# The pixel table of a bilinear sampler, laid out by columns instead of by rows, with each pixel beside its right neighbour

### What does this kernel compute?

```python
def bilinear_sample(fm, pts):
    x = (pts[..., 0] + 1.0) * 0.5 * (W - 1)
    y = (pts[..., 1] + 1.0) * 0.5 * (H - 1)
    x0 = jnp.clip(jnp.floor(x), 0.0, W - 2); y0 = jnp.clip(jnp.floor(y), 0.0, H - 2)
    wx = jnp.clip(x - x0, 0.0, 1.0);         wy = jnp.clip(y - y0, 0.0, 1.0)
    v00 = gather(y0i, x0i);     v01 = gather(y0i, x0i + 1)
    v10 = gather(y0i + 1, x0i); v11 = gather(y0i + 1, x0i + 1)
    return v00*(1-wx)*(1-wy) + v01*wx*(1-wy) + v10*(1-wx)*wy + v11*wx*wy

q_feat  = bilinear_sample(feature_map, ref)           # 1024 queries of 64 channels
queries = q_feat @ W_q.T
h   = gelu(layer_norm(q_feat @ W_o1 + b_o1, ln_g, ln_b))
off = (h @ W_o2 + b_o2).reshape(B, Nq, 8, 2) * 4.0
sampled = bilinear_sample(feature_map, ref + off * scale)   # 8 points per query
keys, values = sampled @ W_k.T, sampled @ W_v.T
# a softmax over the 8 points of each query gives 1024 tokens; the 128 tokens of txt are appended
h = h + attention(layernorm(h))        # causal, 1152 tokens, one head of 64
h = h + moe(layernorm(h))              # 16 experts, the best 2 of each token
```

### What does the change do?

The table becomes column-major (entry number x * H + y instead of y * W + x), and an entry holds the pixel and its right neighbour. On the partition of column x the tile `rows` now has, for each image row, the pixel of column x and that of column x+1. To get the second, each image row is transposed once more from one column on (127 columns), and copied out by ScalarE on 127 partitions. `rows` has four slots of 4 image rows instead of two of 16 with one carried over, and `write_table` writes each slot as soon as it is full, with 2 KB runs (4 rows x 512 bytes) instead of 512-byte runs. The copy that carried a row over goes. Index and corner weights follow the new layout; the gather still fetches 1 KB. The strings of `TURNS` are new for all five engines.

```diff
-                order += [("rows", (ch, half, g)), ("copy_rows", (ch, half, g))]
+                for d in range(2):
+                    order += [("rows", (ch, half, g, d)), ("copy_rows", (ch, half, g, d))]
+                order += [("table", (4 * ch + 2 * half + g,))]
...
-        rows = sb("rows", [P, 2, 2, CR + 1, C])
+        rows = sb("rows", [P, QUARTERS, 2, RQ, 2, C])
...
-        tab_v = [t.rearrange("(b y x) c -> b y x c", y=H, x=W) for t in tables]
+        tab_v = [t.rearrange("(b x y) c -> x b y c", y=H, x=W) for t in tables]
...
-            def write_table(pair, par, ch):
-
-                sp.wait_ge(*rows_sb.rise(pair, 4 * (ch + 1)))
-                sp.wait_ge(*carry.rise(pair, ch + 1))
...
-                for b in range(2):
-                    src = rows[:, ch % 2, b, first:first + n, :]
-                    src = bass.AP(tensor=src.tensor, offset=src.offset,
-                                  ap=[list(src.ap[0]), [C, n], [1, 2 * C]])
-                    dst = tab_v[par][b, y0:y0 + n].rearrange("y x c -> x y c")
-                    sp.dma_start(dst, src).then_inc(table_in[ch % 2].sem, 16)
+            def write_table(pair, par, q):
+
+                sp.wait_ge(*rows_sb.rise(pair, 2 * (q + 1)))
...
+                sp.dma_start(tab_v[par][:, :, RQ * q:RQ * q + RQ, :].rearrange("x b y c -> x b (y c)"),
+                             rows[:, q % QUARTERS].rearrange("p b y k c -> p b (y k c)")
+                             ).then_inc(table_in[q % QUARTERS].sem, 16)
...
-            def rows_turn(pair, par, ch, half, g):
+            def rows_turn(pair, par, ch, half, g, d):
...
                 for r in range(4):
-                    last = pe.transpose(bank(3, r * P, r * P + P),
-                                        fm[:, half, (4 * g + r) * W:(4 * g + r + 1) * W], ident)
+                    x0 = (4 * g + r) * W
+                    last = pe.transpose(bank(3, r * P, r * P + P)[0:P - d], fm[:, half, x0 + d:x0 + W], ident)
...
+            def copy_rows(pair, par, ch, half, g, d):
+                n, q = 8 * ch + 4 * half + 2 * g + d, 4 * ch + 2 * half + g
+                if d == 0:
+
+                    act.wait_ge(*(table_in[q % QUARTERS].rise(pair, 16 * ch) if ch
+                                  else table_in[q].rise(pair - 1, 16 * NCH)))
+                    if q % QUARTERS == 0:
+                        act.wait_ge(*(qf_ps.rise(pair, ch) if ch else qf_ps.rise(pair - 1, NCH)))
                 act.wait_ge(*rows_ps.rise(pair, n + 1))
-                r0 = 1 + HR * half + 4 * g
-                copy(rows[:, ch % 2, :, r0:r0 + 4, :].rearrange("p b r c -> p r b c"),
-                     bank(3).rearrange("p (r b c) -> p r b c", r=4, b=2)).then_inc(rows_sb.sem, 1)
...
+                copy(rows[0:P - d, q % QUARTERS, :, :, d, :].rearrange("p b r c -> p r b c"),
+                     bank(3)[0:P - d].rearrange("p (r b c) -> p r b c", r=4, b=2)).then_inc(rows_sb.sem, 1)
...
-                step(stt(idf, cb[:, :, 1], float(W), cb[:, :, 0], ALU.mult, ALU.add))
+                step(stt(idf, cb[:, :, 0], float(H), cb[:, :, 1], ALU.mult, ALU.add))
```

More of the change, by code:

```diff
@@ L45 @@
 HR = CR // 2
+QUARTERS, RQ = 4, CR // 4
 NG = 4
@@ L215, in grid_stages @@
             for g in range(2):
-                order += [("rows", (ch, half, g)), ("copy_rows", (ch, half, g))]
+                for d in range(2):
+                    order += [("rows", (ch, half, g, d)), ("copy_rows", (ch, half, g, d))]
+                order += [("table", (4 * ch + 2 * half + g,))]
             if ch < NCH - 1:
                 order += [("load", (2 * ch + 2 + half,))]
-        order += [("table", (ch,)), ("sample", (ch,)), ("feature", (ch,)),
+        order += [("sample", (ch,)), ("feature", (ch,)),
                   ("turn_feature", (ch,)), ("feature_t", (ch,)), ("query", (ch,)), ("copy_query", (ch,))]
@@ L233 @@
     "tensor":
-        "xxtxtkxtkaxgtgaxgkagagxtagxaxgskxgssxqgtgxsaqgsxtgkgsgxqagxqkxgskxgtxgqxasxaxtqgsxtgxaxgkxgtgxtxqsxk"
-        "xsxqgtagsqkaaqgkgssaqtgskqagagqaqaaqtaggkgtgagkgaagtgagkgtgggkgtgkgtgkgggrgtgkgkgagtgaaaatsaksqsaskq"
-        "tsqasaqsskqaqsstaqgtqaskgskaktqssaqtktqaqsakaqaqtqkaaaxkxtxkxtxaxkaaxaxx",
+        "xxtxtkxtkxgaagtxgaagkgtgxagxkgagxgsgxsgtgsxqgsaqxgsqgasgkgxsgxgtgsgxgkgxqgxgagxgtgqxagxtxgkgqxtxsgxt"
+        "gkxaxgtgxqkxsagxtxgqkgqssqagsatgasgksgqgaqgatgqaqgkgaqgagagkgtgggagkgagagtgkgtgagkggggkgtgrgkggtggkg"
@@ L237 @@
+        "gggggggtgagtgagkgagaatsakssqtksqasqaskaqtsskqaqssaaqtksqasqgatqaskqsgsqtkaqktaqtqaxkaxaaxtktxkxaxkaa"
+        "xaxx",
     "scalar":
-        "xxttkaxtagaxkgtagaagaxtggavkxagxsgkxgqtsgqsggvxggsxqkgtkgxxqkgsxxqtgvtgxstxgggxtxkgqqxtsxgkqqgvkstgk"
-        "qqgtgsqgvqkgqqtggkgagaagagtavgaktggkgggvtgakgtgkgvetggggekggtkevgagaagagaakataasvtkqgsqskqssqkqtqstv"
-        "qqtgkksvstqketeeqkqqtvskqqtvqkxkxtkxavtxaaakaavxxa",
+        "xxttkxaatgkxagataavgagggktxaggxgagkgxgssgqxtgsqgggvgxgkgxggqsggxgsgxgtgqgxtkgxqtgvxgxtgkqsgtxxkgqgxt"
@@ L241 @@
+        "xkgsgqvqtgkgstggqgkqggsqvgqgqtggqkgggagkggagatgagavagkgtkgvgggkgtgggtagkeeevggkgggggggtgggavgtgagkga"
+        "agtgakgaaaavtskqssqkqsgtsqktkqsvqqesqtvqqksgeqtekqtskkvqtqtxvkxqtktxakxvaaakaavxxa",
     "vector":
-        "wawaaaaawaaxaaaaaaawvxvwwvvxwavvvvavvavvxaaawaxaaavvvvvvwwxaavvaaavxvwvwxawwxaavxvvavvaaaavvvaaaaavv"
-        "vvvwaawvvaavaaaaaaaaaaaaaaavvveeewvvwveevvvveeeeeevvavwaaaeaaaaaaaaveeeeeawevaeeeeeeevvveravvvvvvvaa"
-        "wawvavrrrrraaavvaaaraaaaarrvrrrevwggggggwggggggvggevvvgegaegevvggggggeegeaeeveeeeeeeaavvvagaavaeavaa"
@@ L245 @@
-        "waaawgagavvwvaavavavvavvgwvegagwggeeeeeeeeeeeevgvvavgvvaavawveaagvvavvvvvvavvvaaaaaawavavavawaxaaaaa"
-        "avvvvxvvvvvvvvaaaaaavaaxaaaavaaa",
+        "waawaaaaaxaawaaaaaawvvvvvwvwxvxaaavvavxvaaaavaawwwxvvavxaawvvvvvaxwavwvxwvaawxvaxavvvvaavvvaavwwaaaa"
+        "aavvvvvwvaavaaaaaaaaaaaaaaaaweeeevvvveevveeeeeevvvveeevvveeeeevvvaaaaaaaveeeeeaaavvawevvarwrrrrrrwrr"
+        "rrarvvaavvveaevvaaaawaaavaaaaaaaewvwveeeeveeeeeevgggggvvgggggggggeeevwvegggggaggggeevaavgvveaaaaeeea"
+        "aegavavvgeavaeawavavwaaeeeavgvvvavavaawvawvavagagvvgvgavgagvwgvgvvvvvvvaevvaveevwaawaaaxaaaaaaaaaaav"
@@ L247 @@
+        "vvvvvxvvvvvvvvaaaaaaavaxaaaavaaa",
     "gpsimd":
-        "pppppppffffffffffffffffffpffffffffffffffffppffpccccccccccccccccccccccccccccccccccccppppp",
+        "pppppppffffffffffffffffffpfffffpfffffffffffffpcccccccccccccccccccccccccccpcccccccccppppp",
     "sync":
-        "gxggxxxggxxxgggxxxxxxgxxxggxxggghggggggggggexhxxxxxexx",
+        "gggxxxgghgxgxggxggxgxgggxxggxxxxgxggxxxgggggggggggggggggggggggghgggegxxxxxxexx",
 }
@@ L471, in build @@
         fm_in = [sig(f"fm_in{n}", 16 * NCH) for n in range(2)]
[L472 to L475, removed]
+        rows_ps = sig("rows_ps", 8 * NCH, 16)
+        rows_sb = sig("rows_sb", 8 * NCH)
+        table_in = [sig(f"table_in{n}", 16 * NCH, 16) for n in range(QUARTERS)]
         qf_ps, qf_sb = sig("qf_ps", NCH, 16), sig("qf_sb", NCH)
@@ L531, in build @@
         stored = sig("stored", 32, 48)
-        spare_rows = sig("spare_rows", 0)
         experts_in = sig("experts_in", 0)
@@ L634, in load_rows @@
                 if hc >= 2:
-                    sp.wait_ge(*rows_ps.rise(pair, 2 * (hc - 1)))
+                    sp.wait_ge(*rows_ps.rise(pair, 4 * (hc - 1)))
                 else:
-                    sp.wait_ge(*rows_ps.rise(pair - 1, 4 * NCH - 2 * (1 - hc)))
+                    sp.wait_ge(*rows_ps.rise(pair - 1, 8 * NCH - 4 * (1 - hc)))
                 sp.dma_start(fm[:, hc % 2, :], x_v[pair.times(1), :, hc, :]).then_inc(fm_in[hc % 2].sem, 16)
-            def write_table(pair, par, ch):
-                sp.wait_ge(*rows_sb.rise(pair, 4 * (ch + 1)))
-                sp.wait_ge(*carry.rise(pair, ch + 1))
-                if ch == 0:
+            def write_table(pair, par, q):
+                sp.wait_ge(*rows_sb.rise(pair, 2 * (q + 1)))
+                if q == 0:
                     for n in range(2):
                         sp.wait_ge(*wcorn[n].rise(pair - 2, 2 * QT_N))
-                n = CR if ch else CR - 1
-                first = 0 if ch else 1
-                y0 = ch * CR + first - 1
-                for b in range(2):
-                    src = rows[:, ch % 2, b, first:first + n, :]
-                    src = bass.AP(tensor=src.tensor, offset=src.offset,
-                                  ap=[list(src.ap[0]), [C, n], [1, 2 * C]])
-                    dst = tab_v[par][b, y0:y0 + n].rearrange("y x c -> x y c")
-                    sp.dma_start(dst, src).then_inc(table_in[ch % 2].sem, 16)
+                sp.dma_start(tab_v[par][:, :, RQ * q:RQ * q + RQ, :].rearrange("x b y c -> x b (y c)"),
+                             rows[:, q % QUARTERS].rearrange("p b y k c -> p b (y k c)")
+                             ).then_inc(table_in[q % QUARTERS].sem, 16)
             def text(pair, par, b):
@@ L690, in expert_store @@
```

(52 more changed lines are left out.)

### What did one profiled run look like?

How to read it: one execution, slowest core, us unless ns; L and a number is a source line. 1 busy time by engine, 2 the same in 40 slices (tenths; PEclk the granted TensorE clock), 3 DMA queues, 4 the chain that set the end, 5 groups by cost and what they waited for, 6 DMA issues and landing times.

```text
span 7146.9 us, 79914 instructions
## 1 busy us (share of the span) xinstructions
PE 4124.8 (58%) x24896; PEld 3511.8 (49%) x24896; DVE 2992.4 (42%) x9660; ACT 2183.2 (31%) x5266; POOL 3161.0 (44%) x3217
## 2 busy tenths in 40 slices
PE   3655655656466565655656556564655756546453
PEld 2544644545455454644545445453544646445342
DVE  1444444353443434435353443534435344444332
ACT  1333332333233232323333323332333323322221
POOL 2444454444534445344444544445354454444423
PEclk9777776777667677767767767776776777667575
DMA  6654452535435253452535425363352534522122
GB/s 190 204 141 134 140 149 81 165 94 170 118 106 165 78 171 114 129 148 78 177 89 155 138 88 161 93 181 108 117 164 70 167 109 147 144 74 78 40 65 69
DMA packets 922747, 894.63 MB, mean 125 GB/s; under 512 B 123866, under 2 KB 804442, under 8 KB 922200
## 3 DMA queue, kind: packets, MB, share of 16 engines
q1 hardware_dynamic: 785800, 577.28, 27.8%
q0 software_dynamic: 136528, 312.25, 15.1%
HBM read 562.75 MB, written 328.03 MB: 125 GB/s over the span
## 4 chain that ended last, share of the span: by engine, by line
PE 32%; another core or an unknown queue 30%; issue 14%; DVE 11%; ACT 10%; SPq 2%; POOL 1%; DMA 1%; DVEq 0%; ACTq 0%; POOLq 0%
PE ps L846 4%; PE ps L860 4%; PE ps L791 3%; PE ps L921 3%; PE ps L997 3%; PE ps L989 3%; PE ps L943 2%; ACT xm L1093 2%; ACT rows L1013 1%; PE ps L933 1%; DVE prod L1193 1%; PE ps L981 1%; ACT kv_sb L1013 1%; PE ps L802 1%
## 5 line engine op out<-in xcount | busy, mean ns | idle before, releaser
L737 POOL DMA_INDIRECT gath<-table,idx x2048 | 2009.2, 981 | 3125.7 <-DVE prod L1193 1649.5
L860 PE MATMUL ps<-w_kv,samp_t 128*128 128x128 f32 x4096 | 708.5, 329 | 111.7 <-issue 58.6
L846 PE MATMUL ps<-const,prod 128*128 128x128 f32 x4096 | 671.7, 319 | 165.6 <-issue 107.9
L1193 DVE TENSOR_TENSOR prod<-gath,corner_w 128x1024 f32<-128x1024 f32 x512 | 622.0, 1218 | 332.6 <-remote 224.8
L753 POOL DMA_INDIRECT xs_d<-xm,row x576 | 586.0, 1017 | 392.6 <-ACT xm L1093 175.5
L769 POOL DMA_INDIRECT ya<-ys_d,row x576 | 556.3, 966 | 449.4 <-DMA ys_d<-yx 243.1
L860 PEld LDWEIGHTS ps<-w_kv,samp_t 128*128 128x128 f32 x4096 | 658.7, 241 | 173.6 <-issue 144.3
L791 PE MATMUL ps<-const,fm 128*128 128x128 f32 x2048 | 407.6, 334 | 547.3 <-issue 295.3
L943 PE MATMUL ps<-v_sb,probs_t 128*128 128x64 f32 x2880 | 433.8, 298 | 463.7 <-ACT probs_t L1013 281.5
L846 PEld LDWEIGHTS ps<-const,prod 128*128 128x128 f32 x4096 | 589.4, 169 | 198.7 <-issue 183.1
L943 PEld LDWEIGHTS ps<-v_sb,probs_t 128*128 128x128 f32 x2880 | 416.5, 218 | 518.6 <-ACT probs_t L1013 346.0
(11 more groups left out here) (162 smaller groups left out, 6471.5 us busy)
## 6 DMA issues: line engine op xcount, KB each, us to landing
table<-rows SPq DMA_DIRECT2D x224, 1024.0 KB
fm<-in_x SPq DMA_DIRECT2D x256, 512.0 KB
wx<-w_d SPq DMA_DIRECT2D x832, 128.0 KB
gath<-table,idx POOLq DMA_INDIRECT x2048
table<-rows SPq DMA_DIRECT2D x32, 960.0 KB
xg<-xs_d SPq DMA_DIRECT2D x208, 130.0 KB
ys_d<-yx SPq DMA_DIRECT2D x208, 128.0 KB
xs_d<-xm,row POOLq DMA_INDIRECT x576
```

Of the source, the lines that this page charges most:

```text
L737: pool.indirect_dma_start(out=gath[:, n % NG, p, :], out_offset=None, in_=tables[par], in_offset=bass.IndirectOffsetOnAxis(ap=idx[:, par, ...
L846: last = pe.matmul(bank(0, p * P, p * P + P), prod[h][:, (p * 2 + dx) * P:(p * 2 + dx + 1) * P], ident, is_transpose=True, start=(dx == 0) ...
L860: last = pe.matmul(bank(1, p * P, p * P + P), samp_t[n % 2][:, (4 * h + p) * P:(4 * h + p + 1) * P], w_kv[:], start=True, stop=True)
L1193: return dve.tensor_tensor(o, a, b, op)
```

### How fast was the old version?

| | us |
|---|---|
| median of 3 runs | 7125.17 |
| lowest and highest | 7122.57, 7137.66 |
| profiled execution | 7148.76 |
| its span | 7146.9 |

### Did it help?

Slower: a run takes 5.2% more time than it did.

| | before | changed |
|---|---|---|
| median us | 7128.35 (10 runs) | 7500.64 (9 runs) |
| lowest to highest | 7120.79 to 7153.37 | 7472.12 to 7559.86 |
| profiled execution | 7148.76 | 7470.96 |
| its span | 7146.9 | 7469.1 |
| ratio, 95% interval | | 1.0525 (1.0497 to 1.0553) |

What follows compares the result with a forecast made beforehand. No engine was taken to bound the kernel by its total; TensorE held 32% of the chain of waits. The sum was 7,125 + 200 - 100, about 7,225 us, with 8 chances in 10 for 7,000 to 7,420 us.

Steps and rivals of the forecast that it cites:

- TensorE's new transposes cost half of their 408 us, 200 us: TensorE's fixed order: new transposes delay what follows; with 32% to 46% of the span resting on it, 200 us slower.
- ScalarE is off the chain for most of the span, so I count little for it; the handshakes are in the half: ScalarE and the one PSUM bank: 512 more copies count little; extra handshakes are included in the 200 us.
- Longer writes and smaller steps gain 100 us: Table writes: 2 KB packets replace 512-byte ones, in smaller steps; 100 us gained, partly from stretches where writes hold engines up.
- Most of the stalls with a small DMA share remain: Stalls where TensorE, VectorE and ScalarE all stand still (DMA share 0.27 in 20 us) aren't from full queues; most remain.
- The rival of a faster kernel: Unknown-queue waits, 30% of the chain, are late transfers and absorb new transposes: 214 us gone, about 6,990 us; faster: chance 0.32.

### Why was the prediction wrong?

The change gives each pixel its right neighbour by transposing every image row a second time, one pixel further, and copying it out again, and writes the table in 2 KB runs. Forecast were 7,225 us (7,000 to 7,420), slower; the kernel took 7500.64 us. The direction was right, and in the main the mechanism; the size was 97 us for what measured 372 us. **The main cause of the slowdown is the doubled transposing, in TensorE's fixed order of stages, and the second round trip between TensorE and ScalarE that each shifted group needs.** With the second transposes and copies taken out and all else kept, the changed kernel took 0.9888 of the time before. In the runs of the experiments, where the kernel before took 7020 us and the changed one 7326.4 us, it is made up so (each row from ratios to the kernel before of the same set of runs; the first ratio is from one chip, the two others from another, which leaves the first two rows less certain than the third; by the medians the rows are -49, +243 and +112 us):

| part, shown by | points | us |
|---|---|---|
| new orders, table layout and 2 KB writes: changed kernel without the second transposes and copies, 0.9888 | -1.1 | -79 |
| all second transposes and copies with no second round trip (eight plain transposes in a row, two copies): 1.029 | +4.0 | +282 |
| the second round trip: 1.029 to 1.0443 | +1.5 | +107 |
| sum (in us, of the unrounded rows) | +4.4 | +311 |

- **"TensorE's new transposes cost half of their 408 us, 200 us."** Too small, and by more than a third with the copies: transposes and copies without the second trip cost 282 us. With the second transposes put in and no copy of theirs (but with the wait for the first copy ahead of them) 266 us came on top (0.9888 to 1.0267), and in the kernel before, with each group of four transposes done twice in a row, 3.4% or about 241 us. That is three fifths to two thirds of 408. The reason given holds: TensorE works in a fixed order and was busy for 58% of the span, so more than half of it, and its idle time is no store that new work can be put into. In the changed kernel it had 299 us more to do and its idle time went from 3022 to 3046 us.
- **"ScalarE is off the chain for most of the span, so I count little for it; the handshakes are in the half."** This step failed: the 200 us for TensorE, ScalarE and handshakes together were 389 us (282 and 107) in the measured parts. ScalarE's share of the chain (10%) says how seldom its own work ended last before; the new copies are different, since each stands between two groups of transposes that use one PSUM bank, and TensorE has to wait for it. The copies alone, with no shifted transposes, cost 65 us. With transposes and copies both there, the second round trip cost 107 us beyond the work, of which up to some 33 us may be the longer form of the shifted transposes (127 columns, 358 against 342 ns each). Of the 214 us that the forecast's net 97 us lacked in those runs, the second round trip is half; the rest is work sized at 200 in place of 282 us, and a gain put at 100 in place of 79 us.
- **The start of the kernel.** The forecast treated the span as one. In its first stretch nothing lies between two round trips, and 32 more of them came out nearly whole: the first gather stood at 180.7 us, at 122.9 us before, and at 127.9 us in the changed kernel without them, so 52.8 us are theirs. They could have been read from the timeline of before, where a group of four transposes starts 1.8 to 1.9 us after the one ahead of it:

```profile
40.40 1.12 PE L791 MATMUL ps<-const,fm 128*128 128x128 f32 x4 [0.69 <-ACT rows L1013]
...
42.29 1.09 PE L791 MATMUL ps<-const,fm 128*128 128x128 f32 x4 [0.78 <-ACT rows L1013]
...
44.07 1.12 PE L791 MATMUL ps<-const,fm 128*128 128x128 f32 x4 [0.69 <-ACT rows L1013]
```

- **"Longer writes and smaller steps gain 100 us."** About right: 1.1%, 79 us (49 us by the medians), for writes, layout and orders together; which of them it was, was not measured. The reason given was weaker than its size: 20 us with a DMA share of 0.96 show full DMA engines, not that another engine waits for them, and at the start of the kernel before they were busy for 0.98 of 40 us while TensorE went on at the pace of the copies. That longer packets promise little was borne out in part: 385,600 packets fewer took 202 us from each DMA engine, a tenth of the hardware queue's time, and most of that was not on the path: the kernel gained 79 us at most, and the DMA share in its middle had been 0.44 before. The Trainium skill, in "DMA: Bandwidth & Descriptors", section "Specifications", puts the smallest transfer for full rate at 512 bytes. By that rule going from 512 bytes to 2 KB gives nothing. The trace doesn't bear that out in full: the tenth of the queue's engine time is what longer packets still gave.
- **"Most of the stalls with a small DMA share remain."** They did: idle time put down to an unknown queue is 32% of the chain after and was 30% before, and 33% in the kernel without the second transposes and copies.
- **The rival of a faster kernel**, by which new transposes fall into waits for late writes: refuted by the same numbers. Writes cost less DMA time and the stalls did not shrink.

The prediction's range ended at 7,420 us. The ratio of the second set of runs, 1.0443, would be 7,444 us of 7128, above it as well.

### What carries over to other kernels?

Transposing a thing twice costs more than its matmuls: each transpose ends in PSUM and has to be copied out, and where the next one uses the same bank, it waits for that copy, so a new stage is priced as a round trip (here 1.86 us, 1.12 of it TensorE's) where nothing else can be put between, and as TensorE's work plus a part of the wait where something can. The Trainium skill, in "TensorE: Matmul & The Clock Gate", section "Part 4: PE-mode transpose", says that the transpose lands in PSUM and needs a copy by VectorE after it; the trace agrees on the copy, which is ScalarE's here, 0.60 us behind every four. Where every engine has a fixed order, don't credit idle time to new work: at 58% busy TensorE took up none of it on balance in the changed kernel (idle for 3022 and 3046 us), and about a fifth of it with the second transposes alone. And a shorter DMA time is worth little if the DMA engines are half idle: a saving of 202 us on each of them came with 49 to 79 us of the kernel's, in which layout and orders have a share that was not measured.

### What did the runs show of the hardware?

- TensorE's granted clock rose with its work: 0.720 on average in the changed kernel without its second transposes, 0.732 with them and without their copies, 0.733 in the kernel before with each transpose done twice, all in one set of runs; at the start, where TensorE does little but such transposes and was busy in 25 of 40 us, it was granted 1.00, its level of 2.4 GHz, throughout. That some of an added matmul's time comes back in this way is likely and was not measured by itself.
- Two kernels, each run on two occasions, differed in ratio by more than their intervals: 1.0525 (1.0497 to 1.0553) and 1.0443 (1.0395 to 1.0492), with the kernel before at 7128 and 7020 us, and at a granted clock of 0.712 in its profile of the first occasion and 0.718 to 0.726 in its runs of the second. Small parts are to be compared within one occasion.
- A packet of 512 bytes more or less in the writes costs about 8 ns of one DMA engine: (31.8 - 28.6) ms for 385,600 packets, with 577 and 579 MB moved. The kernel before with its transposes twice and the changed kernel without its second transposes, in one set of runs, give the same: 27.2% of 7271.2 us against 25.6% of 6976.2 us is 192 us on each of 16 engines.
